# Pairwise field products on one core: plain weights by halves, a staging ring of 14, field loads in quarters, 11 more Strassen pairs

### Which function is being tuned?

```python
# r_emb_inputs (2048, 16, 256), weight (120, 256, 256), bias (120, 256), all float32
row_idx, col_idx = np.triu_indices(16, k=1)
p = emb_inputs[:, row_idx]
q = emb_inputs[:, col_idx]
out = jnp.einsum('bpe,pef->bpf', p, weight) * q + bias
```

### What was edited?

- `w_plain` holds one pair rather than two, with one slot for each half; a slot is rounded and subtracted (128x256 each) once the half two before it has been multiplied.
- `STAGES` goes from 12 to 14, and a turn that only begins a Strassen pair takes 2 stages rather than 4.
- Biases of the first half of a two-half turn are added, and its store issued, within the turn itself; before, all of them in the next turn.
- The 1 MB field loads move from ACT's queue to SP's as four 256 KB pieces, two of them usually a turn later than the others.
- `SHARE` is raised: 15 from 9 to 10, 12 from 7 to 8, and 9, 8, 7 and 6 pairs by one each; the last row of all keeps 9. The Strassen pairs go from 124 to 135 of 240.

```diff
-STAGES = 12
+STAGES = 14
-PLAIN_BLOCK = ((A11, A12), (A21, A22))
+PLAIN_BLOCK = ((1, 0), (0, 1))
-SHARE = {15: 9, 14: 9, 13: 8, 12: 7, 11: 7, 10: 6, 9: 5, 8: 4, 7: 3, 6: 2, 5: 2}
+SHARE = {15: 10, 14: 9, 13: 8, 12: 8, 11: 7, 10: 6, 9: 6, 8: 5, 7: 4, 6: 3, 5: 2}
...
+    while CHUNKS * (pairs - share - len(trail)) < share:
+        share -= 1
...
-            if turn.a or turn.b:
-                turn.h = half
+            if turn.b:
+                turn.h, turn.h_c11 = half, half + 3
                 half += 4
+            elif turn.a:
+                turn.h_c11 = half
+                half += 2
...
+def loads_in(turn):
+    quarters = []
+    for key, u in LOADS[turn.prior.n] if turn.prior else []:
+        if not urgent(key):
+            quarters.append((key, None, 1))
+    for key, u in LOADS[turn.n]:
+        quarters.append((key, u, 0))
+        if urgent(key):
+            quarters.append((key, None, 1))
+    return quarters
+
+def urgent(key):
+    return key in ((0, 1, 0), (0, 0, 0), (1, 13, 0), (1, 1, 0), (1, 0, 0))
...
+def prepares(turn):
+    return [half.next for half in turn.halves if half.next and half.next.count >= 2]
...
-        w_plain = sbuf("w_plain", [P, 2, 2, 4, P], F32R)
+        w_plain = sbuf("w_plain", [P, 2, CHUNKS, 2, P], F32R)
...
 SyncE:
+            def load_field(key, behind, c):
...
+                for t in range(TILES):
+                    sp.dma_start(fields[:, place(*key), c, tile(t)], x_cols[:, f, c, block_tile(blk, t)]
+                                 ).then_inc(landed[place(*key)], 16)
...
             for turn in TURNS:
                 a, b = turn.a, turn.b
+                if turn.prior:
+                    store_plain(turn.prior.halves[-1])
                 if b:
-                    store_c11(b, turn.prior.h + 3)
-                for half in turn.prior.halves if turn.prior else []:
-                    store_plain(half)
-                if plain_coming(turn):
-                    load_behind_plain(plain_coming(turn))
-                if b:
+                    store_c11(b, turn.prior.h_c11)
+                early = len(turn.halves) == 1
+                if early and b:
                     store_c12(b, turn.h + 2)
+                for half in prepares(turn):
+                    if half.m == 1:
+                        load_behind_plain(half.unit)
+                if not early:
+                    store_plain(turn.halves[0])
+                    if b:
+                        store_c12(b, turn.h + 2)
+                for key, behind, c in loads_in(turn):
+                    load_field(key, behind, c)
                 if a:
                     load_behind_strassen(a)
                 if b:
                     store_c2(b, turn.h)
...
 TensorE:
-                    if m == 0:
-                        pe.wait_ge(w_lo_ready, u.n + 1)
+                    pe.wait_ge(w_lo_ready, half.count + 1)
...
 ScalarE:
-            def round_weights(n):
-                wait_raw(PLAIN[n])
-                if n >= 2:
-                    act.wait_ge(plain_done, CHUNKS * (n - 1))
-                nc.scalar.copy(w_plain[:, n % 2, HI], raw_of(PLAIN[n])).then_inc(w_hi_ready, 1)
+            def round_weights(half):
+                wait_raw(half.unit)
+                if half.count >= 2:
+                    act.wait_ge(plain_done, half.count - 1)
+                nc.scalar.copy(w_plain[:, HI, half.m], raw_of(half.unit)[:, half.m::2]).then_inc(w_hi_ready, 1)
...
             for turn in TURNS:
+                ready = prepares(turn)
+                if len(ready) == 2:
+                    round_weights(ready[0])
+                if turn.prior:
+                    add_plain_bias(turn.prior.halves[-1])
...
-                for key, behind in LOADS[turn.n]:
-                    load_field(key, behind)
                 if rounds_next(turn):
                     round_row(turn.row + 1, 0)
+                    if a is None:
+                        round_row(turn.row + 1, 1)
+                if not early:
+                    add_plain_bias(turn.halves[0])
+                    if b:
+                        add_c12_bias(b, turn.h + 2)
                 if b:
-                    add_c12_bias(b, turn.h + 2)
                     add_c2_bias(b, turn.h)
...
 GpSimd:
-            def low_weights(n):
-                pool.wait_ge(w_hi_ready, n + 1)
-                nc.gpsimd.tensor_tensor(w_plain[:, n % 2, LO], raw_of(PLAIN[n]), w_plain[:, n % 2, HI].bitcast(F32),
-                                        ALU.subtract).then_inc(w_lo_ready, 1)
+            def low_weights(half):
+                pool.wait_ge(w_hi_ready, half.count + 1)
+                nc.gpsimd.tensor_tensor(w_plain[:, LO, half.m], raw_of(half.unit)[:, half.m::2],
+                                        w_plain[:, HI, half.m].bitcast(F32), ALU.subtract).then_inc(w_lo_ready, 1)
```

More of the change, by code:

```diff
@@ L76, in __init__ @@
         self.before = None
+        self.next = None
         self.strassens = 0
@@ L87, in __init__ @@
         self.h = None
+        self.h_c11 = None
         self.next = self.prior = None
@@ L111, in halves_by_turn @@
     share = SHARE.get(pairs, 0)
-    halves = CHUNKS * (pairs - share)
     if not share:
@@ L115, in halves_by_turn @@
     trail = [(False, CHUNKS)] if row == BLOCKS * ROWS - 1 else []
+    while CHUNKS * (pairs - share - len(trail)) < share:
+        share -= 1
+    halves = CHUNKS * (pairs - share)
     halves -= CHUNKS * len(trail)
@@ L128, in all_turns @@
     turns, half = [], 0
-    pending, last_in, unit = None, {}, None
+    pending, last_in, unit, previous = None, {}, None, None
     plains, strassens, weights = [], [], []
@@ L160, in all_turns @@
                 last_in[banks] = this
+                if previous:
+                    previous.next = this
+                previous = this
                 half += 2
@@ L236, in all_landings @@
     for key in FIRST_LOADS + [key for t in TURNS for key, _ in LOADS[t.n]]:
-        counts[place(*key)] += 1
+        counts[place(*key)] += 1 if key in FIRST_LOADS else CHUNKS * TILES
         landings[key] = counts[place(*key)]
     return landings
+def loads_in(turn):
[10 more added lines that the diff above has]
+    return key in ((0, 1, 0), (0, 0, 0), (1, 13, 0), (1, 1, 0), (1, 0, 0))
 LANDINGS = all_landings()
@@ L251, in rounds_next @@
         return turn.left == (2 if turn.length == 4 else 0)
-    late = row_field(turn.row + 1) in (0, 1, START)
-    return turn.left == {3: 2, 4: 3, 5: 4}.get(turn.length, 4 if late else 5)
+    late = {0: 4, 1: 4, START: 2}.get(row_field(turn.row + 1), 5)
+    return turn.left == {3: 2, 4: 3, 5: 4}.get(turn.length, late)
 def lowers_next(turn, t):
@@ L297, in all_stores @@
         tiles = [(t.h, 2), (t.h + 2, 1)] if t.b else []
-        tiles += [(t.h + 3, 1)] if t.a else []
+        tiles += [(t.h_c11, 1)] if t.a else []
         for h, length in tiles + [(half.h, 2) for half in t.halves]:
@@ L307 @@
 STORES, FREED_BY = all_stores()
[L310 to L319, removed]
 def interaction_kernel(nc, xt, wt, bt, out):
@@ L377, in interaction_kernel @@
         s_multiplied = sem("s_multiplied")
-        act_biased = sem("act_biased")
-        pool_biased = sem("pool_biased")
+        biased = sem("biased")
         s_biased = sem("s_biased")
@@ L417, in load_behind_plain @@
                 if u.raw + RAWS < len(WEIGHTS):
-                    sp.wait_ge(w_lo_ready, u.n + 1)
+                    sp.wait_ge(w_lo_ready, CHUNKS * (u.n + 1))
                     load_weights(u.raw + RAWS)
@@ L431, in store_plain @@
             def store_plain(half):
[L432 to L435, removed]
+                sp.wait_ge(biased, half.count + 1)
                 u = half.unit
@@ L450, in store_c2 @@
                 sp.dma_start(out_cols[:, s.pair, 1, block_cols(s.blk)], two_stages(h)).then_inc(stored[h % STAGES], 16)
+            def load_field(key, behind, c):
+                blk, f, again = key
+                if c == 0:
+                    if behind in PLAIN:
+                        sp.wait_ge(multiplied, CHUNKS * (behind.n + 1))
+                    elif behind:
+                        sp.wait_ge(s_multiplied, 4 * (behind.n + 1))
+                    elif again:
+                        row = ROWS * blk + ROWS - (2 if f == 15 else 1)
+                        sp.wait_ge(x_lo_ready, TILES * (row + 1))
+                        for k in range(4):
+                            sp.wait_ge(t_summed[k], TROWS.index(row) + 1)
+                for t in range(TILES):
+                    sp.dma_start(fields[:, place(*key), c, tile(t)], x_cols[:, f, c, block_tile(blk, t)]
+                                 ).then_inc(landed[place(*key)], 16)
             load_weights(0)
@@ L457, in _ @@
             load_first(FIRST_LOADS[0])
+            sp.dma_start(biases[:], bt).then_inc(bias_landed, 16)
             load_weights(2)
             load_first(FIRST_LOADS[1])
-            sp.dma_start(biases[:], bt).then_inc(bias_landed, 16)
```

(71 more changed lines are left out.)

### What does the profiler show before the change?

How to read it: one execution, slowest core, us unless ns; L and a number is a source line. 1 busy time by engine, 2 the same in 40 slices (tenths; PEclk the granted TensorE clock), 3 DMA queues, 4 the chain that set the end, 5 groups by cost and what they waited for, 6 DMA issues and landing times.

```text
span 1269.5 us, 18199 instructions
## 1 busy us (share of the span) xinstructions
PE 1240.5 (98%) x5408; PEld 1018.2 (80%) x5408; DVE 953.9 (75%) x1213; ACT 982.7 (77%) x1613; POOL 748.0 (59%) x1112
## 2 busy tenths in 40 slices
PE   8999899999999999999899998999999999999998
PEld 7877678888888888887688776788888888888886
DVE  5688677787878687876657886788878787878765
ACT  5667678888877888878666776787888877888886
POOL 2345456766757676766523454567677666767662
PEclk9999999999999999999999999999999999999999
DMA  9867677887877788879878676787878677888885
GB/s 326 324 236 285 233 282 251 296 295 251 301 255 274 250 299 295 302 272 390 313 237 310 237 283 234 276 281 271 307 261 289 246 274 251 313 282 306 272 315 233
DMA packets 132386, 355.76 MB, mean 280 GB/s; under 512 B 14144, under 2 KB 14272, under 8 KB 132288
## 3 DMA queue, kind: packets, MB, share of 16 engines
q1 hardware_dynamic: 123040, 318.94, 69.9%
q10 hardware_dynamic: 9248, 35.65, 9.1%
HBM read 102.88 MB, written 251.66 MB: 279 GB/s over the span
## 4 chain that ended last, share of the span: by engine, by line
PE 88%; DMA 6%; ACT 3%; DVE 2%; issue 1%; ACTq 0%; SPq 0%; DVEq 0%
PE parts L512 42%; PE sums L503 40%; PE parts L503 5%; DMA out<-staged 5%; DVE staged L891 1%; ACT staged L680 1%; DMA fields<-xt 1%; ACT staged L698 1%; ACT staged L694 0%; ACT x_split L655 0%; ACT w_plain L618 0%; DVE x_split L844 0%; ACTq L712 0%; DVE parts L910 0%; DVE staged L895 0%
## 5 line engine op out<-in xcount | busy, mean ns | idle before, releaser
L503 PE MATMUL sums<-x_split,w_plain 128*128 128x512 f32 x2436 | 604.7, 393 | 19.3 <-DVE staged L891 19.1
L503 PEld LDWEIGHTS sums<-x_split,w_plain 128*128 128x128 f32 x2436 | 459.4, 189 | 121.3 <-DVE staged L891 18.0
L891 DVE TENSOR_TENSOR staged<-sums,fields 128x1024 f32<-128x1024 f32 x203 | 248.4, 1224 | 220.6 <-PE sums L503 182.3
L512 PE MATMUL parts<-t_split,w_strassen 128*128 128x512 f32 x1488 | 391.0, 389 | 0.7 <-DVE parts L910 0.6
L895 DVE TENSOR_TENSOR staged<-parts,fields 128x512 f32<-128x512 f32 x496 | 332.8, 684 | 5.5 <-DMA out<-staged 1.2
L512 PEld LDWEIGHTS parts<-t_split,w_strassen 128*128 128x128 f32 x1488 | 279.1, 188 | 59.7 <-issue 1.5
L512 PE MATMUL parts<-x_split,w_strassen 128*128 128x512 f32 x1116 | 294.8, 390 | 0.0
L680 ACT ACTIVATE staged<-staged,biases 128x1024 f32<-128x1024 f32 x232 | 259.5, 1148 | 3.1 <-DVE staged L891 3.1
L512 PEld LDWEIGHTS parts<-x_split,w_strassen 128*128 128x128 f32 x1116 | 210.2, 188 | 43.9
L765 POOL TENSOR_TENSOR w_plain<-raw,w_plain 128x512 fp32r<-128x512 f32 x116 | 155.2, 1338 | 131.7 <-ACT w_plain L618 128.3
L798 POOL TENSOR_TENSOR w_strassen<-raw,w_strassen 128x384 fp32r<-128x384 f32 x124 | 126.9, 1023 | 138.6 <-ACT w_strassen L637 137.7
(11 more groups left out here) (25 smaller groups left out, 956.2 us busy)
## 6 DMA issues: line engine op xcount, KB each, us to landing
out<-staged SPq DMA_DIRECT2D x356, 512.0 KB, 4.1
out<-staged SPq DMA_DIRECT2D x248, 256.0 KB, 3.1
raw<-wt SPq DMA_DIRECT2D x240, 256.0 KB, 4.5
fields<-xt ACTq DMA_DIRECT2D x34, 1024.0 KB, 8.0
fields<-xt SPq DMA_DIRECT2D x3, 1024.0 KB, 11.4
fields<-xt SPq DMA_DIRECT2D x2, 512.0 KB, 6.1
biases<-bt SPq DMA_DIRECT2D x1, 120.0 KB, 11.1
```

The costliest lines, as they stand in the source:

```text
L503: mm = pe.matmul(bank, w_plain[:, u.n % 2, w, PLAIN_BLOCK[m][c]], x_split[:, turn.row % 2, x, c, tile(t)], start=(c == 0 and w == HI and x ...
L512: mm = pe.matmul(parts[:, bank], w_strassen[:, w, weights], samples(x), start=(opens and w == HI and x == HI), stop=(closes and w == LO), ...
L891: nc.vector.tensor_tensor(two_stages(half.h), done, fields[:, place(*second_key(u)), m], ALU.mult).then_inc(multiplied, 1)
```

### How long did it take before?

| what | value |
|---|---|
| time, median of 3 runs | 1271.75 us |
| time of the profiled execution | 1271.34 us |
| its span in the profile | 1269.5 us |
| PE busy | 1240.5 us (98%), 5408 matmuls |
| ACT busy | 982.7 us (77%) |
| DVE busy | 953.9 us (75%) |
| POOL busy | 748.0 us (59%) |
| HBM traffic | 102.88 MB read, 251.66 MB written, 279 GB/s over the span |

### What did the forecast say?

The prediction took TensorE to bound the kernel wherever mixed rows run, with waits for DVE and stores costing time elsewhere. 1271.75 us less 7.4 for matmuls and 9 for waits gave about 1255 us, 8 times in 10 between 1246 and 1265.

### What happened to the run time?

The kernel now needs 2.7% less time.

The kernel after takes 1237.37 us (median of 4 runs, 1236.77 to 1237.92), against 1271.42 us for the kernel before (4 runs): a ratio of 0.9732, 95% interval 0.9715 to 0.9749, or 34 us less.

The account below looks back on a forecast made before the run.

Parts of the forecast that it names:

- 11 more Strassen pairs drop 33 matmuls, or 7.4 us: In the mixed rows, where TensorE is busy throughout, each added pair saves 3 matmuls, shortening the path to the end by 7.4 us.
- Ring, order and loads win less than half of the 19.1 us that TensorE waits for DVE, about 9 us with the clock: Outside full-rate stretches, two more stages, earlier biases and stores, and changed field loads cut TensorE's waits, gaining about 9 us.
- Some 49 us are lost in all, 9.7 us of them around the plain rows of the second block: Over the span, 5408 matmuls would take 1221 of 1269.5 us; 9.7 us of the loss lies from 625 to 720 us.
- the sum: Whole kernel: 1271.75 us less 7.4 us for matmuls and 9 us for waits and clock, about 1255 us.
- The denser rows have room on ACT and DVE: In mixed rows, ACT (84% busy) and DVE (81%) can take the extra work of more Strassen pairs.
- The plain weights' shorter lead fits if ACT comes in time: At plain halves, 0.74 us subtraction and an estimated 0.4 us rounding fit within the next half's 2.7 us.
- the rival: In plain stretches ACT's bias waits for DVE, delaying weights: 32 us over some 40 halves, ending at 1296 us; slower: chance 0.07.

### Why was the prediction right in direction and wrong in size?

The forecast was 1255 us, in a range from 1246 to 1265 us; the kernel took 1237.4 us. "Faster" was right, and the range was missed by 8.6 us.

**The main cause.** The raised shares (11 more Strassen pairs) are the largest part of the gain, and not by their matmuls alone. The kernel before took 1270.0 us and, with the new shares alone, 1246.4 us: 23.6 us less. With all of the change but the new shares it took 1257.0 us, against 1272.4 us for the kernel before beside it: 15.4 us less. Both together took 34 us off, 5 us less than the two gains added, so they cure some of the same waits. 33 matmuls at 0.2267 us are 7.5 us. The rest of what the shares give, 12 us with the other parts in place and 16 us without them, is waits. With the other parts in place most of it stands in the rows of 6 and 7 pairs: with the old shares in these two rows alone the kernel took 1248.8 us, 11.5 us more than the kernel after, of which 2.7 us are matmuls. With the old shares these rows need turns of plain halves only (a plain half is 12 matmuls into an accumulator that DVE then empties), and the mixed turn after one has no Strassen pair to end. Plain halves then follow each other through one accumulator with 3 matmuls (0.68 us) between them, less than the 1.22 us of DVE's multiply out of it, and TensorE stood idle for 0.8 us at such a step with no store late. A smaller part of those 8.8 us are half weights that came 1.03 us late at one step in each block.

**"11 more Strassen pairs drop 33 matmuls, or 7.4 us" was the step that failed.** The count and the price were right (443 matmuls in 100 us before and after). It took the shares to be worth their matmuls only, and they were worth 23.6 us alone. The table also sets what kinds of turns there are, and so what work stands between two uses of an accumulator. The forecast read the losses off the waits and looked for their remedy among the ring, the order and the loads alone.

**"Ring, order and loads win less than half of the 19.1 us that TensorE waits for DVE, about 9 us with the clock" was right in one order of the parts only, and there by luck.** Behind the new shares (1246.4 to 1237.4 us) these parts and the half weights won 9.0 us, but with the old shares left 15.4 us. The wait was the right one: 13.7 of its 19.1 us stood behind late stores, and 2.1 us of it are left in the kernel after. "Less than half" had no row behind it, since the start and the end that it held fixed are no part of the 19.1 us. In the kernel after, the ring is the largest of these parts: with 12 stages it took 1252.4 us. Biases and stores at their old places gave 1242.0 us. The loads back on ACT's queue in pieces of 1 MB gave 1237.5 us, no difference.

**"Some 49 us are lost in all, 9.7 us of them around the plain rows of the second block" was read a little wrong.** At 0.2267 us a matmul the kernel before lost 43.5 us. Of the 9.7 us, 7 us are one wait behind a late store in the last row of the first block, with the slow matmuls after it. Neither moves the sum, which took nothing from the 49 us.

**"The denser rows have room on ACT and DVE" was right.** From 870 to 970 us TensorE kept 443 matmuls in 100 us with ACT busy for 86% and DVE for 83%.

**"The plain weights' shorter lead fits if ACT comes in time" was right, and the rival (weights that come late, 0.8 us at some 40 halves) was real elsewhere.** Rounding takes 0.40 us and the subtraction 0.75 us, within the 2.7 us of a half, and in the kernel after TensorE waits for no plain weights. But with its ring cut to 12 stages, weight loads waited 7.2 us in all for the subtraction, and with plain turns in the row of 6 pairs a single wait was 1.03 us. The kernel after with 12 stages is also 6.0 us slower than the kernel before with only the new shares (1252.4 against 1246.4 us), which has 12 stages too. No run separates the half weights from the other differences of those two kernels, so their price without the ring isn't shown by itself; that the freed space pays for it is what the two times suggest.

**What stays open.** Why the new shares alone, with the ring of 12, also cut TensorE's waits behind late stores isn't shown. A ring of 14 with whole weights, or without the new order, was not run in the kernel before. Of the 16.5 us that the kernel after still loses, 7.8 us lie before 80 us and 6.1 us after 1170 us, at the start and the end.

### What carries over to other kernels?

Price a change of mix by the schedule that it makes, not only by the operations that it saves: list for the old and the new table what TensorE does between two uses of the same accumulator, and compare it with the time that the engine behind it needs to empty it (here 0.68 against 1.22 us). Sort the waits by what stands behind them before choosing a remedy: here 13.7 of 19.1 us stood behind late stores and the rest at one kind of step in the schedule. Don't add the gains of two remedies that act on the same waits: here 23.6 and 15.4 us alone made 34 us together. A buffer that is halved to make another deeper needs both halves of the trade tried together.

### What did the runs show of the hardware that was not expected?

A wait cost more than its length. After TensorE stood idle for 3.46 us in the kernel before, its next 12 matmuls took 4.61 us instead of 2.88 us, and the five microseconds around them had a granted clock of 0.66 (windows of the kernel before, same columns as above):

```profile
140.00:145.00 5.00, 4.84 (x14) 3.87 (x15) 1.93 (x4) 0.00 (x0) 0.25 (x1) 0.66 0.31 108
145.00:150.00 5.00, 5.00 (x24) 4.13 (x23) 4.17 (x5) 3.13 (x6) 1.60 (x2) 1.00 0.15 56
```

A mean of 0.66 is a mix of the levels of 1.2 and 2.4 GHz; in the next five microseconds it is back at 1.00. The 1.7 us on top made this wait worth 5.2 us. The same followed the waits of 4.34 and 3.07 us: the granted clock was 0.51 from 632.5 to 639.5 us and from 772.5 to 776 us. The Trainium skill, "TensorE: Matmul & The Clock Gate", section "What's actually happening", says that the engine's recent activity sets which of the two rates it gets; the rows of 140 and 145 us agree.

Moving 35 MB of field loads from one queue to another and cutting them into quarters changed nothing in the time (1237.5 against 1237.4 us), though DMA engines were busy for some 80% of the span.
